# One graph layer on one core: relation 0 by plain products, block products from relation 1 on

## What was changed

Relation 0 becomes 20 plain products (ten tiles, two halves of the columns) ahead of the block products, which now cover relations 1 to 4. The sums of x blocks are made during steps 10 to 18, in one pass per pair from XTH and XTL, without the copies that ACT kept of the transposes; the edges are loaded at the start of SP's program, and DVE works on the edge words without units in between. In the mix, the attention is transposed beside row 1 of its step and the output product stands beside row 3 (before: rows 2 and 4).

```diff
+WHOLE = 1
+SREL = GROUPS[0][1] - WHOLE
-HALF0 = H_REL + 2 * SREL
+HALF0 = H_REL + 2 * (WHOLE + SREL)
+H_UNITS = H_REL + 2 * WHOLE
+U0 = NT * H_UNITS
-PH2 = NT + (UNITS + 1) // 2
+PH2 = U0 + UNITS // 2
...
-RUN_ENDS_AT = ((18, 3), (19, 3), (20, 7), (21, 7))
-SCATTER_FROM, SCATTER_EACH = 27, 3
+RUN_ENDS_AT = ((19, 3), (20, 3), (22, 3), (23, 3))
+SCATTER_FROM, SCATTER_EACH = 26, 3
...
-SUMS_OUT_AT = (-1, 1, 2, 4, 6)
-SUMS_HI_AT = (8, 9, 11, 12, 13)
+SUMS_HI_AT = (12, 13, 15, 16, 18)
+SUMS_OUT_AT = SUMS_HI_AT
+FIRST_PIECES = (21, 25)
+FIRST_AT = (10, 11, 13, 14, 16)
+FIRST_ROWS = 24
...
+            load_edges()
             load_edge_ends()
...
             def sums_x(p):
...
+                v.tensor_tensor(sx_tile(p)[:, 2:4, :].rearrange("p a n -> p (a n)"), flat(XTH), flat(XTL),
+                                ALU.add).then_inc(sx_summed, 1)
...
             def sums_lo(p):
...
+                dve.wait_ge(sx_hi, p + 1 + after_xth)
+                v.tensor_tensor(sx_tile(p).bitcast(F32R), sx_tile(p), SXH[:].bitcast(F32),
+                                ALU.subtract).then_inc(sx_summed, 1)
...
-            next_unit()
-            sums_x(2)
-            sums_lo(2)
-            next_unit(2)
...
+            for p in range(PAIRS):
+                sums_x(p)
+                sums_lo(p)
             edge_words()
...
-                if 1 <= t <= NT and (at, k) == (0, 2):
+                if 1 <= t <= NT and (at, k) == (0, 1):
                     attention_t(t - 1)
-                if 1 <= t <= NT and (at, k) == (0, 4):
+                if 1 <= t <= NT and (at, k) == (0, 3):
                     mix(t - 1)
...
-            for n in range(NT):
+            for n in range(U0):
                 product(n, beside)
             for w in range(UNITS):
-                unit(w, beside, NT + w // 2, HK * (w % 2))
+                unit(w, beside, U0 + w // 2, HK * (w % 2))
...
             def sums_hi(p):
...
+                act.wait_ge(sx_summed, 6 * p + 5 + after_ln)
...
+                a.activation(SXH[:], sx_tile(p), ACT.Copy).then_inc(sx_hi, 1)
...
-                if PAIRS <= n + 1 < NT:
-                    keep_x(n + 1)
```

More of the change, by code:

```diff
@@ L78 @@
 HK = KT // 2
-SREL = GROUPS[0][1]
+WHOLE = 1
+SREL = GROUPS[0][1] - WHOLE
 ORDER = (1, 2, 6, 7, 4, 5, 3)
@@ L180, in pair_unit @@
 def pair_unit(n, k):
-    return 2 * (n - NT) + k // HK
+    return 2 * (n - U0) + k // HK
 def unit_of(w):
@@ L190, in t_row @@
 def t_row(j, k):
-    return KT + HK * j + k
+    return KT * H_UNITS + HK * j + k
 def std_row(q):
-    return KT + HK * NRUN + q - KT * HALF0
+    return q if q < KT * H_UNITS else KT * H_UNITS + HK * NRUN + q - KT * HALF0
 def run_of(r, i):
     return RUNS.index((r, i))
-BLOCKS_TO = [NT + sum(i in BLOCK_OF for _, i in RUNS[:j]) * PAIRS for j in range(NRUN + 1)]
+BLOCKS_TO = [U0 + sum(i in BLOCK_OF for _, i in RUNS[:j]) * PAIRS for j in range(NRUN + 1)]
 def block_of(w):
@@ L226, in low_on_dve @@
 def low_on_dve(j, k):
-    at = NT + j * PAIRS // 2
+    at = U0 + j * PAIRS // 2
     return j > 0 and (k % 2 == 1 or at >= COUNTED_AT)
@@ L233, in low_table @@
     table, counts = [], [0, 0]
-    for x in range(KT + HK * NRUN + KT * (NH + 2 - HALF0)):
-        j, k = divmod(x - KT, HK)
-        on_dve = x < KT or (j < NRUN and low_on_dve(j, k)) or             (std_row(KT * HALF0) <= x < std_row(KT * (HALF0 + 1)) and k % 2 == 1)
+    for x in range(KT * H_UNITS + HK * NRUN + KT * (NH + 2 - HALF0)):
+        j, k = divmod(x - KT * H_UNITS, HK)
+        on_dve = x < KT or (0 <= j < NRUN and low_on_dve(j, k)) or             (std_row(KT * HALF0) <= x < std_row(KT * (HALF0 + 1)) and k % 2 == 1)
         counts[on_dve] += 1
@@ L259, in block_at @@
 def block_at(n):
-    return n if n < NT else n + SKIP
+    return n if n < U0 else n + SKIP
 def prods_to(e):
-    return e + 1 if e < NT else NT + UNITS + e - E0 + 1
+    return e + 1 if e < U0 else U0 + UNITS + e - E0 + 1
 PRODS = prods_to(NE - 1)
@@ L669, in x_place, with sx_tile, sums_out, ring_base @@
             return {1: (p, 0), 2: (p, HK), 4: (PAIRS + p, HK)}.get(i, (PAIRS + p, 0))
[L671 to L698, removed]
+        def sx_tile(p):
+            at = 2 + 2 * (p % 2)
+            return XS[:, at:at + 2, :].rearrange("p a (b c) -> p (a b) c", b=2)
+        def sums_out(eng):
+            eng.wait_ge(sx_out[0], 96 + after_first)
+            eng.wait_ge(sx_out[1], 64 + after_first)
         def std_count(q):
+            if q < KT * H_UNITS:
+                return 32 + 16 * ((q - KT) // RAWS + 1)
             s = q % RAWS
-            return 32 + 16 * (len(RING_ROWS) // RINGS) + 16 * len(range(KT * HALF0 + (s - KT * HALF0) % RAWS,
-                                                                        q + 1, RAWS))
+            return ring_base(s) + 16 * (len(RING_ROWS) // RINGS) + 16 * len(
+                range(KT * HALF0 + (s - KT * HALF0) % RAWS, q + 1, RAWS))
+        def ring_base(s):
+            return 32 + (16 * sum(q % RAWS == s for q in range(KT, KT * H_UNITS)) if s < RAWS else 0)
         def prod_bank(e):
@@ L709, in unit_bank @@
         def unit_bank(u):
-            return 4 + (u + (u >= NT + UNITS)) % 4
+            return 4 + u % 4
         def unit_free(eng, u):
-            if u < NT or u >= NT + UNITS:
-                eng.wait_ge(ev, u + 1 if u < NT else u - NT - UNITS + E0 + 1)
+            if u < U0 or u >= U0 + UNITS:
+                eng.wait_ge(ev, u + 1 if u < U0 else u - U0 - UNITS + E0 + 1)
                 return
-            r, i, p = unit_of(u - NT)
+            r, i, p = unit_of(u - U0)
             if i == 1:
@@ L882, in load_raw @@
                 h, k = q // KT, q % KT
+                if KT <= q < KT * H_UNITS:
+                    low_done(sp, max(q, KT + RAWS) - RAWS if q >= KT + RAWS else RAWS - 1)
                 if h >= HALF0:
@@ L916, in load_piece @@
                 sp_rows = slice((HK * back + k) * P, (HK * back + k + 1) * P)
-                return sp.dma_start(to, weight[r][sp_rows, HW * side:HW * side + HW])
+                return sp.dma_start(to, weight[WHOLE + r][sp_rows, HW * side:HW * side + HW])
             def load_t(j, k):
@@ L924, in load_t @@
                         low_done(sp, t_row(run_of(r - 1, 5), k))
+                    else:
+                        sp.wait_ge(prod, 2 * NT)
                     load_piece(TA[k], r, 0, 0, k).then_inc(piece_in[k], 16)
@@ L979, in store_sums_x @@
             def store_sums_x(p):
[L981 to L990, removed]
+                sp.wait_ge(sx_hi, p + 1 + after_xth)
+                sp.dma_start(sx_d[p, 0], SXH[:].bitcast(I32)).then_inc(sx_out[p % 2], 16)
+                sp.wait_ge(sx_summed, 6 * p + 6 + after_ln)
+                sp.dma_start(sx_d[p, 1], sx_tile(p).bitcast(I32)).then_inc(sx_out[p % 2], 16)
+            load_raw(KT)
             load_x(6)
-            load_t(0, 1)
-            load_t(0, 2)
+            load_raw(KT + 1)
+            load_raw(KT + 2)
             load_x(7)
-            load_t(0, 3)
+            load_raw(KT + 3)
             load_x(8)
-            load_t(1, 0)
-            load_t(1, 1)
-            load_t(1, 2)
+            load_raw(KT + 4)
+            load_raw(KT + 5)
             load_x(9)
-            load_t(1, 3)
-            raw_next = KT * HALF0
+            raw_next = KT + 6
             def unit_loads(w):
@@ L1077, in _ @@
                     store_late_x(n - PAIRS - 1)
-                for w in range(pair_unit(n, 0), pair_unit(n + 1, 0)) if NT <= n < PH2 else ():
+                for w in range(pair_unit(n, 0), pair_unit(n + 1, 0)) if U0 <= n < PH2 else ():
                     if w < UNITS:
@@ L1084, in _ @@
                             raw_next += 1
-                if n in (NT - 1,):
-                    store_sums_x(0)
+                while n < U0 and raw_next < min(KT * (h + 1) + min(t, KT) + RAWS, KT * H_UNITS):
+                    load_raw(raw_next)
+                    raw_next += 1
+                if n in SUMS_OUT_AT:
+                    store_sums_x(SUMS_OUT_AT.index(n))
+                for run in range(2):
+                    if 0 <= n - FIRST_PIECES[run] < HK:
+                        load_t(run, n - FIRST_PIECES[run])
+                if n == U0 - 1:
+                    raw_next = KT * HALF0
                 if n == PH2 - 1:
@@ L1253, in first_rows @@
                 pool.wait_ge(xtl_ready, p + 1)
[L1254 to L1264, removed]
+                if p < 2:
+                    pool.wait_ge(xt_ps, NT)
+                else:
+                    pool.wait_ge(sx_out[p % 2], 32 * (p // 2) + after_first)
+                g.tensor_tensor(sx_tile(p)[:, 0:2, :].rearrange("p a n -> p (a n)"), flat(XTH), flat(XTL),
+                                ALU.add).then_inc(sx_joined, 1)
             row_scales(0)
@@ L1293, in _ @@
             row_scales(3)
-            low_t(0, 0)
+            low_rows(KT)
             row_scales(4)
-            low_t(0, 1)
-            low_t(0, 2)
+            low_rows(KT + 1)
```

(106 more changed lines are left out.)

107 lines of the change are left out of this document (30 added, 77 removed).

## What the kernel has to compute

```python
# x (1250, 1024); 20000 edges, sorted by dst, each with one of 8 types (relations)
xn = layernorm(x)
# graph part
out = xn @ root + bias
for r in range(8):
    mask = (edge_type == r)
    sums = segment_sum(xn[src] * mask[:, None], dst, num_segments=1250)
    cnt = segment_sum(mask, dst, num_segments=1250)
    out = out + (sums / maximum(cnt, 1.0)[:, None]) @ weight[r]      # weight[r] (1024, 1024)
u = out
z = concatenate([u, xn], axis=1) @ w_gate + b_gate
h = tanh(u) * z + xn * (1.0 - z)
# mix: attention with a second-order feature map, 8 heads of 16
n = rms_norm(xn, gamma); q, k, v = n @ w_q, n @ w_kv
q, k = second_taylor_expansion(q * 16 ** -0.5), second_taylor_expansion(k)
kv_state = einsum('nd,ne->de', k, v); den = q . sum(k)
mix = (q @ kv_state / maximum(den, 1e-5)) @ w_out
x = x + h + mix
# feed-forward part, with blockwise FP4 rounding of its inputs and weights
x = x + fp4_ffn(layernorm(x))
```

## Where the time went without the edit

| what | value |
|---|---|
| time, median of 3 runs | 1575.03 us (1568.33 to 1579.21) |
| time of the profiled execution | 1572.56 us |
| its span in the trace | 1570.8 us |
| mean granted clock of TensorE | 0.984 |
| PE busy | 1484.0 us (94%), 6838 matmuls |
| DVE busy | 1090.0 us (69%) |
| POOL busy | 818.7 us (52%) |
| ACT busy | 492.4 us (31%) |
| chain that ended last | PE 59%, DVE 15%, issue 9%, DMA 7%, POOL 6%, ACT 3% |
| block products (line 2470), mean of one matmul | 408, 395 and 395 ns, 700 each |
| plain products (line 2447), mean of one matmul | 389, 387 and 386 ns, 880 each |

### Profiler output for the unedited kernel

How to read it: one execution, slowest core, us unless ns; L and a number is a source line. 1 busy time by engine, 2 the same in 40 slices (tenths; PEclk the granted TensorE clock), 3 DMA queues, 4 the chain that set the end, 5 groups by cost and what they waited for, 6 DMA issues and landing times.

```text
span 1570.8 us, 19747 instructions
## 1 busy us (share of the span) xinstructions
PE 1484.0 (94%) x6838; PEld 1206.6 (77%) x6838; DVE 1090.0 (69%) x1613; ACT 492.4 (31%) x748; POOL 818.7 (52%) x692
## 2 busy tenths in 40 slices
PE   6879999989899988997999999999999989999998
PEld 6857777767676765886888888888888777888997
DVE  5676856557767738613879898786676774798986
ACT  5642332242343332332222222222222113334331
POOL 5551276756576651578645455445566644243230
PEclk9989999999999999998999999999999999999999
DMA  6598847748666674766877787777899885542111
GB/s 218 203 340 271 284 131 237 256 143 268 209 219 204 221 251 138 254 242 216 289 239 265 247 274 260 260 258 235 281 363 330 301 297 189 189 168 74 41 41 51
DMA packets 166660, 351.68 MB, mean 224 GB/s; under 512 B 28585, under 2 KB 42144, under 8 KB 166552
## 3 DMA queue, kind: packets, MB, share of 16 engines
q1 hardware_dynamic: 94760, 198.49, 37.3%
q0 software_dynamic: 33056, 83.02, 16.9%
q10 hardware_dynamic: 38736, 68.83, 11.8%
HBM read 269.35 MB, written 93.17 MB: 231 GB/s over the span
## 4 chain that ended last, share of the span: by engine, by line
PE 59%; DVE 15%; issue 9%; DMA 7%; POOL 6%; ACT 3%; ACTq 0%; SPq 0%; POOLq 0%; DVEq 0%
PE ps L2447 26%; PE ps L2470 16%; PE ps L2714 3%; DMA u_sum<-u_rows 3%; PE ps L2765 2%; PE ps L2598 2%; POOL weight_list L1308 2%; PE ps L2723 2%; POOL WL L1241 1%; PE ps L2554 1%; DVE prefix L2103 1%; PE ps L2805 1%; PE ps L2590 1%; DMA edge_words<-in_edge_type 1%; POOL source_rows L1315 1%
## 5 line engine op out<-in xcount | busy, mean ns | idle before, releaser
L2447 PE MATMUL ps<-WH,XTH 128*128 128x512 f32 (+1 forms) x880 | 342.1, 389 | 4.7 <-DVE XTL L1500 4.6
L2447 PE MATMUL ps<-WL,XTH 128*128 128x512 f32 (+1 forms) x880 | 340.1, 387 | 0.0
L2447 PE MATMUL ps<-WH,XTL 128*128 128x512 f32 (+1 forms) x880 | 340.0, 386 | 0.0
L1315 POOL DMA_INDIRECT source_rows<-relation_rows,row_list x180 | 221.0, 1228 | 212.1 <-DVE u_sum L2154 113.8
L2470 PE MATMUL ps<-WH,XTH 128*128 128x512 f32 x700 | 285.8, 408 | 17.4 <-ACT ps L2985 9.2
L2470 PE MATMUL ps<-WH,XTL 128*128 128x512 f32 x700 | 276.6, 395 | 0.0
L2470 PE MATMUL ps<-WL,XTH 128*128 128x512 f32 x700 | 276.6, 395 | 0.0
L1336 POOL DMA_INDIRECT edge_lists<-edge_words x160 | 198.9, 1243 | 56.5 <-issue 42.3
L2447 PEld LDWEIGHTS ps<-WH,XTH 128*128 128x128 f32 x880 | 166.8, 190 | 39.7 <-DVE XTL L1500 6.9
L2447 PEld LDWEIGHTS ps<-WL,XTH 128*128 128x128 f32 x880 | 166.7, 189 | 32.1
L2447 PEld LDWEIGHTS ps<-WH,XTL 128*128 128x128 f32 x880 | 166.4, 189 | 31.8
(11 more groups left out here) (397 smaller groups left out, 2274.7 us busy)
## 6 DMA issues: line engine op xcount, KB each, us to landing
relation_rows<-product_rows ACTq DMA_DIRECT2D x160, 256.0 KB, 4.3
RAW<-in_L_gnn_weight SPq DMA_DIRECT2D x128, 256.0 KB, 5.3
XTH<-x_sums SPq DMA_DIRECT2D x100, 256.0 KB, 3.7
XTL<-x_sums SPq DMA_DIRECT2D x100, 256.0 KB, 4.9
weight_sums<-in_L_gnn_weight SPq DMA_DIRECT2D x40, 256.0 KB, 4.9
weight_differences<-in_L_gnn_weight SPq DMA_DIRECT2D x40, 256.0 KB, 5.7
u_rows<-u_sum SPq DMA_DIRECT2D x20, 512.0 KB, 6.0
RAW<-in_L_gnn_w_gate SPq DMA_DIRECT2D x32, 256.0 KB, 4.8
```

The costliest lines, as they stand in the source:

```text
L1315: return g.indirect_dma_start(out=XG[:, slot, :].bitcast(F32), out_offset=None, in_=y_d[group], in_offset=bass.IndirectOffsetOnAxis(ap=row ...
L2447: mm = t_.matmul(ps[:, bank, 0:w], a[:, t, k, :], b, start=(k == 0 and j == 0), stop=(k == KT - 1 and j == 2))
```

## Timing with the edit

The kernel needs nearly the same time, 0.3% more.

The changed kernel is slightly slower: 1576.71 us (median of 14 runs, 1572.3 to 1583.04) against 1571.28 us (14 runs on the same chips), a ratio of 1.003 with a 95% interval of 1.0016 to 1.0044. The profiled executions agree: the span is 1575.7 us after and 1570.8 us before.

What follows compares the result with a forecast made beforehand. TensorE was taken to bound the kernel where the change acts, except at the start of the block products. Terms of 13.6 - 26 - 2 + 4 - 1 gave -11 us, so 1563 us, range 1546 to 1580.

Steps and rivals of the forecast that it cites:

- 60 more matmuls, 13.6 us on the path: In relation 0, plain products take 480 matmuls for 420, adding 13.6 us on TensorE's path.
- The rush at the start of the block products goes, 26 us: In the stretch holding relation 0, some 26 us of waits and lower clock go as sums, weights and edges spread out.
- the prediction's stretch of 121 us: Stretch holding relation 0 before the change: 121 us, against 95 us for 420 matmuls at the steady pace.
- The first ten products gain 2 us: First ten products lose ScalarE's copies and VectorE's extra differences, so 2 us of the 4.6 us XTL waits goes.
- A new wait at step 19, 4 us: At row 3 of step 19 TensorE wants run ends; edge words need some 6 us behind step 18's sums: 4 us.
- The mix, 1 us: In the mix, rows keep their distance of two; at most 1 us of the 5.7 us attn_t waits returns.
- What follows is the same work at the same pace: Behind the terms summed, the rest of the kernel was claimed to be unchanged in work and pace.
- The way to the other side that the prediction named: At step 19 and first block units, TensorE stands 15 us for late sums and low rows, clock falling; end 1580 us.
- those within 1%: For the whole kernel's time, the outcome within 1% of the kernel before, given a chance of 0.47.

## Looking back

### Why the prediction was wrong

The forecast was 1563 us, 11 us faster by the sum of its terms; measured were 1576.71 us, 0.3% slower than the kernel before (ratio 1.003, 1.0016 to 1.0044). The time lies inside the range given, 1546 to 1580 us, on the other side of the kernel before. That it does is luck: one term was 20 us too small, and gains that the sum did not have stood against it. **The main cause is one new wait: TensorE stands 24.2 us at step 19 for the run ends of the edges**, because VectorE begins the edge words only behind the last sums of x, and those sums are one serial chain that begins at step 12 and goes pair by pair through a single buffer, some 13.7 us a pair. Where VectorE's order was changed so that the edge words came first, with TensorE's places for the run ends moved earlier to suit, that wait was gone and the kernel took 1557.07 us (0.9926 of the kernel before, 0.9899 to 0.9954). Where the chain of sums began 10 us earlier, the wait was 12.1 us and the time 1560.42 us (0.9937, 0.9915 to 0.9959); with the buffer doubled it was 16.3 us and 1567.5 us (0.9976, 0.9959 to 0.9993).

Point by point:

- *60 more matmuls, 13.6 us on the path.* Right as a size: plain products of relation 0 ran at 0.225 us a matmul (218 in 49 us). By the first key heads of the mix both kernels have done the same 420 matmuls of relation 0; behind that point the changed kernel has 60 more to do.
- *The rush at the start of the block products goes, 26 us.* Right in part. Before, the stretch from the end of the tenth product (72.7 us) to the key heads (192.7 us) lasted 120.0 us, and 420 matmuls at the steady 0.227 us are 95.3 us, so 24.7 us went there. Not all of that could go: the prediction's stretch of 121 us holds 442 matmuls and not 420, and the other 22, smaller ones among them, are up to 5 us of its 26. Nor did VectorE stand 13.31 us for the edges, as the prediction has it: that is the time of their load, and VectorE was idle 8.0 us of it. The waits for preset banks (9.2 us) and for low weights (4.6 us) are not in the changed kernel's first 200 us, but the new wait covered others: where the edge words came first, TensorE stood 7.6 us for low weights, and the same count still loses 12.9 us where it lost 24.7 (108.2 us from the tenth product to the key heads, less 95.3).
- *The first ten products gain 2 us.* Too small: TensorE is through with them 6.7 us earlier, at 66.0 us. Its waits for XTL fell from 4.6 to 0.5 us; of the 6.7 us, 3.8 are less idle time until then (12.2 us in place of 16.0) and the rest is less busy time (53.7 us in place of 56.7), which no run took apart.
- *A new wait at step 19, 4 us.* **This is the step that failed.** It was taken from ScalarE's step numbers (12, 13, 15, 16, 18), as if the sums were made at those steps, with "some 6 us" for the edge words behind step 18. The step says only when ScalarE may begin at the earliest. What set the pace is the round of a pair: 1.93 us on ScalarE, 2.29 us on VectorE, some 2 us until SP issues the store behind a load of weights, 7.2 to 7.3 us until it lands, some 13.7 us in all. The last low part ended at 136 us, 18 us behind the moment at which TensorE asked. The 6 us for the edge words were right. Of the 24.2 us of wait, 7.9 went with a second buffer alone and 12.1 with the earlier start alone, and 9.7 stayed with both. So the single buffer is the smaller part of it, 7.9 us with the start at step 12 and 2.4 us with the earlier start: with both edits ScalarE and VectorE waited for no store, and a pair still took 11.9 to 12.7 us, the sums on VectorE and GpSimd and the high part on ScalarE one behind the other. More came behind the wait: the granted clock was 0.56 from 142 to 148 us, the lower of its two levels (1.2 of 2.4 GHz) for most of it, where 18 matmuls went in the time of 27, about 2 us; and 2.1 us for the first key features. From the end of the tenth product to the key heads the changed kernel lost 31.7 us (127.0 less 95.3), where the kernel before had lost 24.7.
- *The mix, 1 us.* Right within the noise: moved alone in the kernel before, its rows gave a ratio of 1.000 (0.998 to 1.002).
- *What follows is the same work at the same pace.* Not quite: from the key heads on the changed kernel took 4.6 us more, with 13.6 us more to do. So some 9 us came back, though a single pair of profiles does not fix the size: the six profiled kernels with relation 0 by plain products, with the same work behind the key heads, took 1374.8 to 1384.6 us there. What they share is less idle time where the mix ends and the gathers begin: from 560 to 720 us TensorE was idle 5.0 us in the changed kernel and 5.0 to 8.7 us in the six, against 13.6 us in the kernel before and 14.5 us in that kernel with the mix's rows moved. Why is not shown by a run.

The account of the two profiles is then: 6.7 us won in the first ten products, 7.0 us lost until the key heads (31.7 against 24.7), 4.6 us lost behind them, together 4.9 us, and the spans differ by 4.9 us. The way to the other side that the prediction named, 15 us of stands at step 19 and at the first block units with the clock falling again and the end at 1580 us, is the mechanism that came about, at step 19 alone: TensorE waited for nothing between 200 and 300 us, where the block units begin, and only later once, 3.7 us, for streamed sums. The time of 1576.71 us falls among those within 1%, which had a chance of 0.47.

That the wait is worth about its length, as long as it is the last one, is shown by the series: waits of 24.2, 16.3 and 12.1 us went with ratios of 1.003, 0.9976 and 0.9937. Further down the time no longer follows clearly: with the second buffer and the earlier start together 9.7 us of wait went with 0.9939 (0.9918 to 0.9961), and with the edge words ahead the ratio of 0.9926 lies within the same intervals. That VectorE is late, and not TensorE early in asking, is shown by the run in which TensorE asked four steps later: it then stood 14.7 us for the key features and 9.5 us for low weights, and took 1579.97 us (1.0054, 1.0034 to 1.0074). What stays open is how much is left: with the edge words ahead, TensorE still stood 7.6 us for low weights, which ScalarE and GpSimd make behind the sums.

### What to carry to other kernels

A step number in an engine's program is an earliest time; the date of a chain of handoffs comes from its slowest round, so add up one whole turn of the buffer (write, read, store, landing; 13.7 us here) and one turn of the work without the buffer (11.9 to 12.7 us here) before setting the place of whoever waits at its end. When work is moved out of one rush, look at what stands behind it in the program of the engine that now does it in one piece: here VectorE's edge words, which had their data from the start, stood until 136 us behind sums that only the block products from step 30 on read. And when a wait is moved later on the waiting engine alone and comes up again elsewhere, it is the producer that must move.

### What the runs showed of the hardware

After a stand of 24.2 us TensorE began at half pace: in the changed kernel's timeline the first matmuls start 0.43 us apart (143.27, 143.70, 144.13 us) and in the steady stretch 0.227 us; the granted clock was 0.50 from 142 to 146 us and back at 1.00 from 148 us. The Trainium skill, "TensorE: Matmul & The Clock Gate", section "Wait — 56ns, not 53.3ns?", gives 426.7 ns from start to start for 512 columns at the lower clock and 215.7 ns at the higher; the trace agrees with the first, and its 227 ns in the steady stretch are a little above the second. The stand costs TensorE its own length and some 2 us more, so its length is nearly all of its price.
